# Earlier issue of weight and x transfers in the opening, and a closer spacing of the hidden-input split, in a banded-attention and ternary-FFN layer

**Profiler page.** One profiled execution on the slowest core, in us unless ns is written; L12 is line 12 of the kernel. 1 busy time (PEld: TensorE's weight loads), 2 busy tenths in 40 slices (PEclk: granted clock), 3 DMA queues, 4 the chain that ended last, 5 costly groups with the idle time before them and its releaser, 6 DMA issues.

```text
span 1330.3 us, 28312 instructions
## 1 busy us (share of the span) xinstructions
PE 1290.0 (97%) x9948; PEld 908.4 (68%) x9948; DVE 941.2 (71%) x2421; ACT 796.3 (60%) x1468; POOL 708.4 (53%) x959
## 2 busy tenths in 40 slices
PE   8879988999999999999999999999999999999997
PEld 5566665767677676777677676776667777666775
DVE  6867978776778767886778767787778767634333
ACT  3788887556665665657566566656656566533332
POOL 3356796545555556555456456555465463425432
PEclk9999999999999999999999999999999999999999
DMA  6887967675587576876678666875758746610000
GB/s 231 288 278 235 270 186 150 152 130 131 126 173 171 110 161 139 161 152 125 139 150 170 136 124 135 178 162 114 152 119 170 135 99 122 126 36 25 25 17 32
DMA packets 397276, 190.75 MB, mean 143 GB/s; under 512 B 318800, under 2 KB 372432, under 8 KB 397136
## 3 DMA queue, kind: packets, MB, share of 16 engines
q1 hardware_dynamic: 396272, 187.37, 63.0%
q10 hardware_dynamic: 864, 1.57, 0.4%
HBM read 84.48 MB, written 25.17 MB: 82 GB/s over the span
## 4 chain that ended last, share of the span: by engine, by line
PE 82%; DVE 4%; POOL 4%; DMA 4%; ACT 3%; issue 3%; SPq 1%; POOLq 0%; ACTq 0%; DVEq 0%
PE J L1613 28%; PE Y L1630 16%; PE J L1550 12%; PE J L1560 7%; PE J L1541 7%; PE S L1613 5%; PE O L1525 4%; PE S L1493 2%; DMA spill<-split 1%; DVE prob L1272 1%; POOL swp L841 1%; DMA W<-in_w_qkv 1%; ACT prob L1025 1%; DVE turned L1282 1%; DMA parts<-in_w_up 0%
## 5 line engine op out<-in xcount | busy, mean ns | idle before, releaser
L1630 PE MATMUL Y<-down_q,room 128*128 128x512 fp8e4 x1024 | 262.3, 379 | 0.6 <-DVE room L1340 0.6
L1550 PE MATMUL J<-xnT,W 128*128 128x512 f32 x512 | 242.5, 600 | 0.7 <-ACT xnT L984 0.6
L1025 ACT ACTIVATE prob<-prob,peak 128x256 f32<-128x256 f32 x512 | 229.7, 498 | 10.8 <-DVE peak L1272 10.6
L1272 DVE CUSTOM_DVE_ANT_0 prob<-S,band,neg_score_scale 128x256 f32<-128x256 f32 x512 | 225.8, 478 | 12.0 <-PE S L1490 6.6
L1613 PE MATMUL J<-xT,gate_q 128*128 128x256 f16 x1760 | 210.2, 273 | 4.0 <-DVE room L1326 4.0
L1613 PE MATMUL J<-xT,up_q 128*128 128x256 f16 x1776 | 212.0, 273 | 1.9 <-DMA xT<-xs 1.9
L1078 ACT ACTIVATE room<-J,sig_scale 128x512 f32<-128x512 f32 x111 | 76.3, 687 | 218.8 <-PE J L1613 218.8
L1613 PEld LDWEIGHTS J<-xT,gate_q 128*128 128x128 fp8e4 x1760 | 171.4, 98 | 49.3 <-DVE room L1326 8.5
L1613 PEld LDWEIGHTS J<-xT,up_q 128*128 128x128 fp8e4 x1776 | 173.3, 98 | 45.8 <-issue 2.0
L1326 DVE SCALAR_TENSOR_TENSOR room<-room,J 128x512 f32<-128x512 f32 x111 | 76.4, 688 | 175.1 <-ACT room L1078 175.0
L875 POOL TENSOR_TENSOR o_n<-o_raw,rinv 128x128 f32<-128x128 f32 x128 | 53.8, 420 | 270.0 <-DVE rinv L1301 270.0
(11 more groups left out here) (159 smaller groups left out, 1976.5 us busy)
## 6 DMA issues: line engine op xcount, KB each, us to landing
spill<-split SPq DMA_DIRECT2D x64, 256.0 KB, 2.6
Qp<-spill SPq DMA_DIRECT2D x127, 128.0 KB, 2.9
Kp<-spill SPq DMA_DIRECT2D x125, 128.0 KB, 3.0
x_in<-in_x SPq DMA_DIRECT2D x32, 256.0 KB, 3.5
X<-in_x SPq DMA_DIRECT2D x32, 256.0 KB, 3.4
out_x<-X SPq DMA_DIRECT2D x32, 256.0 KB, 3.3
room<-in_w_gate SPq DMA_DIRECT2D x12, 512.0 KB, 7.0
room<-in_w_down SPq DMA_DIRECT2D x10, 512.0 KB, 4.9
```

The costliest lines, as they stand in the source:

```text
L1025: e = nc.scalar.activation(prob[:, prob_home(U), a, :], prob[:, prob_home(U), a, :], ACT.Exp, bias=peak[:, prob_home(U), a:a + 1], scale=-1.0)
L1272: e = nc.vector.tensor_tensor_reduce(out=prob[:, prob_home(U), a, :], in0=S_ps[U % 2][:, a * 2 * P:(a + 1) * 2 * P], in1=mask[:], scale=ne ...
L1550: e = pe.matmul(dst[:], W[:, part, c, g * P:(g + 1) * P], xnT[:, c, :], start=(c == 0), stop=(c == DC - 1))
L1630: e = pe.matmul(Y_ps[t][:], h[:, q % HELD, part, (a * HT + t) * P:(a * HT + t + 1) * P], down_q[:, 2 * pair + a, :], start=(pair == 0 and ...
```

**Old kernel.**

| | before |
|---|---|
| median of 3 runs | 1336.84 us |
| all runs | 1332.5, 1336.84, 3490.76 us |
| profiled execution, its time | 1332.5 us |
| profiled execution, its span | 1330.3 us |
| mean granted TensorE clock | 0.995 |
| PE busy | 1290.0 us (97%) |
| PE weight loads busy | 908.4 us (68%) |
| DVE busy | 941.2 us (71%) |
| ACT busy | 796.3 us (60%) |
| POOL busy | 708.4 us (53%) |
| HBM read, written | 84.48 MB, 25.17 MB |

**Reference program.**

```python
x = x + _layernorm(attn(_layernorm(x), W_qkv, W_out, b_out))
x = x + _layernorm(ffn(_layernorm(x), W_up, W_gate, W_down))

def attn(x, W_qkv, W_out, b_out):
    q, k, v = split_heads(x @ W_qkv)                 # 16 heads of 32
    q, k = rope(q), rope(k)
    mask = (j <= i) & (j >= i - 128)
    scores = where(mask, q @ k.T / sqrt(32), finfo.min)
    return merge_heads(softmax(scores) @ v) @ W_out + b_out

def ternary_quant(w):
    scale = mean(abs(w)) + 1e-8
    return clip(round(w / scale), -1, 1) * scale

def ffn(x, W_up, W_gate, W_down):
    up, gate = x @ ternary(W_up).T, x @ ternary(W_gate).T
    return (silu(up) * gate) @ ternary(W_down).T
```

**Change tried.** In the opening, SyncE no longer waits for the packed keys before it issues x of the next tile and two pieces for the sum (numbers 4 and 5), and ahead of the second group's query spill it also issues the bias and Wo, which it used to issue in slot 10. ScalarE issues pieces 2 and 3. In every half, the second tile of the hidden input is split and turned one slot earlier.

```diff
             sp.wait_ge(k_spilled, 16)
             pack_k_row(sp, 0, 0)
-            sp.wait_ge(k_packed, 64)
-            for m in range(AHEAD // 2, AHEAD):
-                load_for_sum(sp, m)
-            spill_q(0, 1)
-            load_for_sum(sp, AHEAD)
             for t in range(TT):
                 load_x(1, t)
-            load_for_sum(sp, AHEAD + 1)
+            for m in range(AHEAD, 3 * PIECES):
+                if load_slot(m) < 0:
+                    load_for_sum(sp, m)
+            sp.dma_start(bias_bc[:], b_out.rearrange("(a n) -> a n", a=1).to_broadcast([P, D])).then_inc(bias_in, 16)
+            sp.dma_start(Wo[:], w_out.rearrange("(c p) n -> p c n", p=P)).then_inc(wo_in, 16)
+            spill_q(0, 1)
             spill_k(0, 1)
             pack_q(0, 1)
             pack_k(0, 1)
@@ SyncE, the slots
-                if s == 10:
-                    sp.dma_start(bias_bc[:], b_out.rearrange("(a n) -> a n", a=1).to_broadcast([P, D])
-                                 ).then_inc(bias_in, 16)
-                    sp.dma_start(Wo[:], w_out.rearrange("(c p) n -> p c n", p=P)).then_inc(wo_in, 16)
...
-                        if s == ff_first_slot(half) - 5 + 3 * t:
+                        if s == ff_first_slot(half) - 5 + 2 * t:
                             turn_hidden_input(half * HT + t)
@@ ScalarE, the opening
             for row in range(1, 4):
                 pack_k_row(act, row, 0)
+            for m in range(AHEAD // 2, AHEAD):
+                load_for_sum(act, m)
             rotated_high(("Q", 1, 0))
@@ ScalarE, the slots
-                        if s == first - 6 + 3 * t:
+                        if s == first - 6 + 2 * t:
                             ff_high(half * HT + t)
```

**Effect.** Run time went up by 0.99%.

| | before | after |
|---|---|---|
| median | 1335.36 us (4 runs) | 1347.18 us (4 runs) |
| profiled span | 1330.3 us | 1344.7 us |

The ratio after to before is 1.0099, with a 95% interval of 1.0079 to 1.0119: some 13 us slower by the ratio. The prediction forecast 3 us faster; 1347.18 us lies above its range of 1326 to 1341. The ratio leaves out one run of the kernel before, of 3490.76 us, which the median of 4 counts.

What follows compares the result with a forecast made beforehand. Transfers and their latencies were taken to set the pace from 24 to 53 us, TensorE from 216 us. Opening -1 us and earlier transpose -2 us gave -3 us of 1336.84: 1334 us, range 1326 to 1341.

Steps and rivals of the forecast that it cites:

- the same edits in later halves: Half-tile edits from 216 us on, where TensorE works 113.01 of 114 us: expected to bring nothing.
- TensorE's 1.9 us wait for the transposed input xT at the first half goes: Second hidden-input transpose, before at 212.67 us behind a spill, now stands ahead of it: -2 us.
- the opening edits are worth -1 us: Opening: x and weight pieces start about 4 us earlier, Wo and bias go ahead of the next spill: -1 us.
- The sum: Opening: Kp stretch 1 to 2 us, 4.6 us extra traffic about 4 covered, gain 1 to 3 us; taken as -1 us.
- 1 to 2 us more were expected: Opening: new traffic beside the first Kp transfer of 4.38 us may stretch it by 1 to 2 us.
- The promised gain, a shorter weight piece: Opening: 1.25 MB leave the stretch in which a weight piece took 6.38 us: a gain of 1 to 3 us.
- a way to a slower kernel: Opening: a 4.25 MB backlog delays first Kp transfer and second group's spill and pack some 6 us: about 1343 us.

**Why the prediction was wrong.**

The main cause: the second tile of the hidden input is split one slot earlier, into the one xs buffer that the first tile's transpose is still reading or has not begun to read. ScalarE stands 37.2 us for it in all, where it stood 2.2 us before, and the tanh that stands behind it in ScalarE's program comes late, so VectorE's product, so the PSUM bank, so TensorE. The closer spacing alone made the kernel 1.0104 times as long (1349.87 us); the same spacing with two xs buffers (and without the bias) took 1332.08 us, ratio 0.9965 to the kernel before, and the two buffers with the old spacing 1331.89 us, ratio 0.9984. With the spacing put back and only the opening changed, the kernel took 1337.25 us, ratio 0.9997.

The size agrees with the trace. From the first to the last matmul of the feed-forward layer's up projection (weights up_q), the kernel before took 1316.6 - 216.1 = 1100.5 us, the kernel after 1330.9 - 218.1 = 1112.8 us: 12.3 us more. In the rows that give this, the times are those of the first and last start:

```profile
L1613 PE MATMUL J<-xT,up_q x1776: 269/273/283, 216.1 to 1316.6; 128*128 128x256 f16 x198
```

```profile
L1611 PE MATMUL J<-xT,up_q x1776: 272/273/283, 218.1 to 1330.9; 128*128 128x256 f16 x198
```

The wait of the weight loads for VectorE's product, first before and then after, went up by 21.0 - 8.5 = 12.5 us:

```profile
PEld J L1613 <- DVE room L1326: 8.5, 10, 1.4
```

```profile
PEld J L1611 <- DVE room L1324: 21.0, 16, 2.9
```

With the closer spacing alone the stretch took 1334.0 - 218.8 = 1115.2 us and that wait 23.7 us; with the closer spacing and two buffers 1315.2 - 214.4 = 1100.8 us and 8.5 us; with only the opening edits 1322.8 - 222.4 = 1100.4 us and 8.5 us.

Point by point:

- That the same edits in later halves, where TensorE hardly waits, should bring nothing: this step failed. It put at nothing a term that cost some 12 us. That TensorE hardly waits says that no time is to be won there, not that none can be lost: the prediction looked at what the earlier transpose would free and not at who must wait for it. At 275 us the tanh was held up 278.76 - 276.58 = 2.2 us, and the weight loads then waited 1.04 us, so TensorE had about 1.1 us of room. TensorE's own waits at 280, 435, 592, 747, 903, 1059 and 1136 us were 0.54, 0.94, 2.08, 0.59, 1.35, 1.80 and 2.45 us: 9.8 us together, where the kernel before had none at the first six places and 0.18 us at the last.
- Why up to 1059 us only every second half loses: there SyncE has the four Qp transfers (1.96 us) and Vc (0.48 us) ahead of the first tile's transpose, so it is issued at 274.77 us, 8.4 us after VectorE finished the split at 265.73 + 0.67 us. At the half between, it was issued at 351.43 us, ScalarE waited only 0.69 us, and TensorE lost nothing; at another, ScalarE waited 2.62 us without a loss. A kernel with both tiles split and turned one slot earlier, three slots apart, issued the first transpose at 267.57 us, ahead of the Qp transfers, and lost nothing at these halves. The half near 1130 us, one of those between, lost 2.45 us though ScalarE waited only 2.60 us: there the kernel before already had TensorE waiting 0.18 us for the product, so no room was left.
- That TensorE's 1.9 us wait for the transposed input xT at the first half goes, -2 us: the wait did go, in every kernel with the second split early, and came back in those without. As time it is not resolved: with two buffers the ratios to the kernel before are 0.9965 [0.9949, 0.998] with the early split and 0.9984 [0.9969, 0.9999] without.
- That the opening edits are worth -1 us: with them alone the ratio is 0.9997 [0.998, 1.0013], which allows -2.7 to +1.7 us. The sum is not contradicted, but its terms did not come out, so its agreement is no confirmation of them. The cost was too small: the first transfer of packed keys (Kp) took 7.27 us after and 5.96 us with the opening edits alone, against 4.38 us, where 1 to 2 us more were expected. The promised gain, a shorter weight piece, is not in the rows (6.62 us after 6.38 us). Where the stretched transfer was given back is not shown. The kernel before was profiled in a short run (1332.5 us, where the median of 25 later runs is 1335.97 us), and openings differ between profiles by more than the terms: without the 1.9 us wait for xT, the first up_q matmuls would have started at 214.2 us in the kernel before, and they started at 218.8 us with the closer spacing alone, whose opening is the same.
- The prediction named a way to a slower kernel: a backlog in the opening that delays the first Kp transfer and the second group's spill. A delay of this kind is seen, as that transfer was stretched by 2.9 us and the second group's key spill was issued at 44.78 us instead of 40.82 us, but with the opening edits alone no loss could be measured. Its 1343 us came nearer to the result than the forecast did, by another mechanism. The opening was thought about in most of the text; the loss lay in the spacing.

The Trainium skill, "PSUM — Partial Sum Buffer", section "Engine vs sequencer instructions", says that the queues of ScalarE, VectorE and GpSimd are strict FIFO. By that rule a wait of the split holds up the tanh behind it, and the trace agrees: the tanh started at 278.76 us though its matmuls had ended at 276.58 us.

**What to carry to other kernels.**

Before an operation is moved earlier, list what it waits for, and look for the one of these that is itself set by another queue's order; a single buffer between two engines and a DMA fixes the smallest distance of its users. Then read what stands behind it in the program of its own engine: an engine that is 60% busy can be the one that breaks a TensorE-bound stretch, when a wait falls just ahead of the one operation that TensorE's bank hangs on. If the distance must shrink, a second buffer takes the wait away; moving both users earlier can only move the meeting to the next producer. With both tiles of the hidden input one slot earlier, ScalarE's wait for the transpose was gone, but it stood 24.9 us for the layer-norm shift that GpSimd works out, and the kernel took 1348.33 us.

**What was not expected of the hardware.**

- In two kernels the loss agrees better with the wait of the weight loads for VectorE's product than with that of the matmuls. In the kernel after: 12.5 us more against 9.5 us more (13.5 - 4.0), where the stretch grew by 12.3 us. With the closer spacing alone: 15.2 us, against 12.2 us, and the stretch grew by 14.7 us. It is no rule: with both tiles one slot earlier the stretch grew by 10.9 us, the weight loads waited 7.2 us more for VectorE's two products, and the matmuls 8.9 us more for VectorE in all.
- From 24 to 53 us, where TensorE waited 6.1 us for Kp, the mean granted clock was 0.82, against 0.94 before with a wait of 2.9 us. From 36 to 40 us, right behind the longer wait, it was 0.50, the lower of the two levels (1.2 GHz and 2.4 GHz); there the score matmuls took 0.31 us each, against 0.22 us before. The first matmuls behind the wait, before and then after:

```profile
32.63 0.22 PE L1489 MATMUL S<-Kc,Qp 128*128 128x128 f16 x1 [2.86 <-DMA Kp<-spill]
```

```profile
36.39 0.27 PE L1487 MATMUL S<-Kc,Qp 128*128 128x128 f16 x1 [6.09 <-DMA Kp<-spill]
36.45 0.31 PE L1488 MATMUL S<-Kp,Qp 128*128 128x128 f16 x1
```
